# An embedding in plain fp32 on 96 partitions, an addition of outputs moved up, and a normalisation moved to VectorE

## The diff under test

The embedding keeps its weights and its inputs in plain fp32, one copy each, with `K1` at 96 partitions in place of 91: the rows from 91 on hold ones in the input and zeros in the weights. One product of 192 columns per position takes the place of the two. The copy by position is done by ScalarE for even chunks and by VectorE for odd ones, the ring of input chunks grows from 5 to 8, and ScalarE alone takes the product out of PSUM. In the second attention the turning of the outputs on TensorE comes ahead of `outputs` of the same pair, and their addition on VectorE ahead of `second` of the fourth pair. In the routing the normalisation goes from GpSimd to VectorE.

```diff
-        RING = 5
-        K1 = CH + 1
+        RING = 8
+        K1 = 96
...
-            wT = sb("wT", [K1, PATCH, 2, C], F32R)
+            wT = sb("wT", [K1, PATCH, C])
             xs = [sb(f"x_chunk{a}", [K1, CHUNK, N * PATCH]) for a in range(RING)]
-            high = [sb(f"x_high{s}", [K1, PATCH, GT], F32R) for s in range(2)]
-            low = [sb(f"x_low{s}", [K1, PATCH, GT], F32R) for s in range(2)]
+            spread = [sb(f"x_spread{s}", [K1, PATCH, GT]) for s in range(2)]
...
-                        whole = lambda: pe.matmul(psY[j % 2][0:r, 0:2 * C], high[s][:, p, at:at + r], wT[:, p, :, :],
-                                                  start=(p == 0), stop=(p == PATCH - 1))
-                        rest = lambda: pe.matmul(psY[j % 2][0:r, 0:C], low[s][:, p, at:at + r], wT[:, p, 0, :],
-                                                 start=False, stop=False)
...
+                        mm = pe.matmul(psY[j % 2][0:r, 0:C], spread[s][:, p, at:at + r], wT[:, p, :],
+                                       start=(p == 0), stop=(p == PATCH - 1))
...
-                def lower(c):
-                    dve.wait_ge(high_made, c + 1)
-                    dve.tensor_tensor(part_of(low, c), by_position(c), part_of(high, c).bitcast(F32), ALU.subtract)\
-                       .then_inc(low_made, 1)
...
+                def spread_out(c):
+                    dve.wait_ge(x_in[c % RING], 16 * (c // RING) + 16)
+                    if c >= 2 * PER:
+                        dve.wait_ge(y_done, Q3 * (c // PER - 1))
+                    dve.tensor_copy(part_of(spread, c), by_position(c)).then_inc(spread_made[1], 1)
...
                 def measure(j):
                     _, r = columns(j)
-                    dve.wait_ge(y_half, j + 1)
-                    dve.tensor_tensor(h_rows[0:r, j, :], psY[j % 2][0:r, 0:C], h_rows[0:r, j, :], ALU.add).then_inc(y_kept, 1)
...
-                    act.activation(h_rows[0:r, j, :], psY[j % 2][0:r, C:2 * C], ACT.Copy).then_inc(y_half, 1)
+                    act.activation(h_rows[0:r, j, :], psY[j % 2][0:r, 0:C], ACT.Copy).then_inc(y_kept, 1)
...
+                        if p == 3:
+                            turn_outputs(i, before)
                         late(p, outputs)
...
-                        if p == 3:
-                            turn_outputs(i, before)
...
                     for p in range(PAIRS):
-                        second(i, p)
                         if p == 3:
                             add_outputs(i, before, OJOB)
+                        second(i, p)
...
-                for j in range(RT):
-                    r = ROWS[j % Q3]
-                    pool.wait_ge(inverted, j // Q3 + 1)
-                    pool.tensor_scalar(x_rows[0:r, j, :], h_rows[0:r, j, :], moment[0:r, j, 0:1], inv[0:r, j:j + 1],
-                                       ALU.subtract, ALU.mult).then_inc(normed, 1)
...
                 def invert(g):
...
+                    dve.wait_ge(inverted, g + 1)
+                    for q in range(Q3):
+                        j, r = Q3 * g + q, ROWS[q]
+                        dve.tensor_scalar(x_rows[0:r, j, :], h_rows[0:r, j, :], moment[0:r, j, 0:1], inv[0:r, j:j + 1],
+                                          ALU.subtract, ALU.mult).then_inc(normed, 1)
```

More of the change, by code:

```diff
@@ L143, in embed @@
             x_in = [sem(f"x_in{a}") for a in range(RING)]
-            w_turned, wT_high_made, wT_made = sem("w_turned"), sem("wT_high_made"), sem("wT_made")
+            w_turned, wT_made = sem("w_turned"), [sem(f"wT_made{k}") for k in range(2)]
             const_made = sem("const_made")
-            high_made, low_made = sem("high_made"), sem("low_made")
-            y_done, y_half, y_kept = sem("y_done"), sem("y_half"), sem("y_kept")
+            spread_made = [sem(f"spread_made{k}") for k in range(2)]
+            y_done, y_kept = sem("y_done"), sem("y_kept")
             measured, moment_made, rooted, inverted = sem("measured"), sem("moment_made"), sem("rooted"), sem("inverted")
@@ L179, in _ @@
                     else:
-                        sp.wait_ge(low_made, c - RING + 1)
+                        sp.wait_ge(spread_made[(c - RING) % 2], (c - RING) // 2 + 1)
                     sp.dma_start(xs[c % RING][0:CH, :, :], x_d[CHUNK * c:CHUNK * c + CHUNK].rearrange("b c t -> c b t"))\
@@ L201, in _ @@
                     if k >= 2:
-                        pe.wait_ge(wT_made, k - 1)
+                        pe.wait_ge(wT_made[k % 2], k // 2)
                     for i in range(4):
@@ L211, in product @@
                     s = (j // Q3) % 2
-                    pe.wait_ge(low_made, PER * (j // Q3) + 2 + j % Q3)
+                    need = PER * (j // Q3) + 2 + j % Q3
+                    pe.wait_ge(spread_made[0], (need + 1) // 2)
+                    pe.wait_ge(spread_made[1], need // 2)
                     if j >= 2:
@@ L216, in product @@
                         if j == 0 and p % 2 == 0:
-                            pe.wait_ge(wT_made, p // 2 + 1)
-                        whole = lambda: pe.matmul(psY[j % 2][0:r, 0:2 * C], high[s][:, p, at:at + r], wT[:, p, :, :],
-                                                  start=(p == 0), stop=(p == PATCH - 1))
-                        rest = lambda: pe.matmul(psY[j % 2][0:r, 0:C], low[s][:, p, at:at + r], wT[:, p, 0, :],
-                                                 start=False, stop=False)
[L222 to L227, removed]
+                            pe.wait_ge(wT_made[(p // 2) % 2], p // 4 + 1)
+                        mm = pe.matmul(psY[j % 2][0:r, 0:C], spread[s][:, p, at:at + r], wT[:, p, :],
+                                       start=(p == 0), stop=(p == PATCH - 1))
                     mm.then_inc(y_done, 1)
@@ L250, in _, with keep_weights @@
                     dve.memset(xs[a][64:K1, :, :], 1.0).then_inc(padded, 1)
[L252 to L255, removed]
-                def lower(c):
-                    dve.wait_ge(high_made, c + 1)
-                    dve.tensor_tensor(part_of(low, c), by_position(c), part_of(high, c).bitcast(F32), ALU.subtract)\
-                       .then_inc(low_made, 1)
+                def keep_weights(k):
+                    dve.wait_ge(w_turned, k + 1)
+                    dve.tensor_copy(wT[:, 2 * k:2 * k + 2, :], two_weights(psW[k % 2])).then_inc(wT_made[1], 1)
+                def spread_out(c):
[3 more added lines that the diff above has]
+                    dve.tensor_copy(part_of(spread, c), by_position(c)).then_inc(spread_made[1], 1)
                 def measure(j):
                     _, r = columns(j)
-                    dve.wait_ge(y_half, j + 1)
-                    dve.tensor_tensor(h_rows[0:r, j, :], psY[j % 2][0:r, 0:C], h_rows[0:r, j, :], ALU.add).then_inc(y_kept, 1)
                     dve.wait_ge(y_kept, j + 1)
@@ L283, in top @@
                                       AX.X, ALU.max, apply_absolute_value=True).then_inc(x_maxed, 1)
[L285 to L288, removed]
+                for k in range(1, PATCH // 2, 2):
+                    keep_weights(k)
+                    if k % 4 == 3:
+                        spread_out(k // 2)
                 dve.wait_ge(const_made, 5)
@@ L293, in _ @@
                         for c in chunks_at(j):
-                            lower(c)
+                            if c % 2 == 1:
+                                spread_out(c)
                     if 1 <= j <= RT:
@@ L305, in _, with keep_weights, spread_out @@
             def _(act):
-                def round_weights(k):
+                def keep_weights(k):
                     act.wait_ge(w_turned, k + 1)
-                    act.activation(wT[:, 2 * k:2 * k + 2, 0, :], two_weights(psW[k % 2]), ACT.Copy).then_inc(wT_high_made, 1)
-                def round_(c):
+                    act.activation(wT[:, 2 * k:2 * k + 2, :], two_weights(psW[k % 2]), ACT.Copy).then_inc(wT_made[0], 1)
+                def spread_out(c):
                     act.wait_ge(x_in[c % RING], 16 * (c // RING) + 16)
@@ L313, in round_ @@
                         act.wait_ge(y_done, Q3 * (c // PER - 1))
-                    act.activation(part_of(high, c), by_position(c), ACT.Copy).then_inc(high_made, 1)
+                    act.activation(part_of(spread, c), by_position(c), ACT.Copy).then_inc(spread_made[0], 1)
                 def spill(j):
@@ L331, in keep @@
                                    psX[j % XS][0:CA, 0:256].rearrange("c (k p) -> c k p", k=2)[:, :, 0:r], ACT.Copy).then_inc(x_kept, 1)
[L333 to L336, removed]
+                for k in range(0, PATCH // 2, 2):
+                    keep_weights(k)
+                    if k % 4 == 2:
+                        spread_out(k // 2 - 1)
                 act.wait_ge(const_made, CONSTANTS)
@@ L342, in _ @@
                         for c in chunks_at(j):
-                            round_(c)
+                            if c % 2 == 0:
+                                spread_out(c)
```

## The program it belongs to

```python
patches = x[:, :, :46 * 16].reshape(64, 90, 46, 16).transpose(0, 2, 1, 3).reshape(64, 46, 90 * 16)
h = einsum("bnf,ef->bne", patches, W) + b            # embedding, W is 192 x 1440
h = h + attention0(layernorm(h))                     # 12 heads, softmax
h = h + experts0(layernorm(h))                       # 4 experts, the best one for each token
# attention1, for each pair of heads (q, k): maps of 46 x 46, four small mixings over heads, then values
h = h + attention1(layernorm(h))
h = h + experts1(layernorm(h))                       # 8 experts, the best two for each token
```

## Baseline

| | before |
|---|---|
| median of 3 runs | 1973.61 us |
| the profiled execution, its own time | 1975.46 us |
| its span in the trace | 1973.5 us |
| TensorE products busy | 1637.0 us (83%) |
| TensorE weight loads busy | 1258.0 us (64%) |
| VectorE busy | 988.9 us (50%) |
| ScalarE busy | 686.4 us (35%) |
| GpSimd busy | 253.8 us (13%) |

### Its profile

One profiled execution on the slowest core, in us unless ns is written; L12 is line 12 of the kernel. 1 busy time (PEld: TensorE's weight loads), 2 busy tenths in 40 slices (PEclk: granted clock), 3 DMA queues, 4 the chain that ended last, 5 costly groups with the idle time before them and its releaser, 6 DMA issues. The chain is left out here.

```text
span 1973.5 us, 27747 instructions
## 1 busy us (share of the span) xinstructions
PE 1637.0 (83%) x9017; PEld 1258.0 (64%) x9018; DVE 988.9 (50%) x2084; ACT 686.4 (35%) x1091; POOL 253.8 (13%) x294
## 2 busy tenths in 40 slices
PE   7999969999997089938998998999989624999990
PEld 6999856667766079825555555555555523999990
DVE  6555244544443133354767667667676533333333
ACT  6444222222223022143554555455545203222220
POOL 1111100000005400050000000000000447000045
PEclk9999987867775589959999999999999555999995
DMA  6231000000005111120000000000000492111123
GB/s 162 76 79 51 1 13 1 0 0 0 0 0 157 48 31 40 32 55 0 1 1 0 0 0 0 0 0 0 0 0 0 143 306 72 46 40 40 40 80 96
DMA packets 70883, 79.40 MB, mean 40 GB/s; under 512 B 7090, under 2 KB 60021, under 8 KB 70838
## 3 DMA queue, kind: packets, MB, share of 16 engines
q1 hardware_dynamic: 63928, 65.27, 11.7%
q0 software_dynamic: 6912, 13.58, 2.3%
HBM read 49.04 MB, written 29.79 MB: 40 GB/s over the span
## 5 line engine op out<-in xcount | busy, mean ns | idle before, releaser
L899 PE MATMUL a_ps_ring<-a_kmix,a_q_masked 102*92 102x368 f32 x768 | 267.0, 494 | 44.3 <-DVE h_rows L1132 30.9
L899 PEld LDWEIGHTS a_ps_ring<-a_kmix,a_q_masked 102*92 102x92 f32 x768 | 121.5, 166 | 153.0 <-issue 39.1
L1042 ACT ACTIVATE a_maps<-a_ps_ring 92x736 f32<-92x736 f32 x192 | 149.8, 780 | 170.0 <-PE a_ps_ring L899 170.0
L1085 DVE SCALAR_TENSOR_TENSOR a_mid<-a_maps,a_conv_wide,a_mid 92x368 f32<-92x368 f32 x336 | 200.9, 598 | 11.9
L218 PE MATMUL tok_ps_y<-tok_wT,tok_x_high 91*128 91x384 f32 (+1 forms) x384 | 205.0, 571 | 0.0
L1727 PE MATMUL ffn_ps_y<-ffn_w,ffn_hidT 128*128 x948 | 167.5, 327 | 3.2 <-DVE ffn_hidT L1796 3.2
L1770 ACT ACTIVATE ffn_hid<-ffn_ps_hid 128x768 f32<-128x768 f32 x79 | 64.1, 811 | 303.7 <-PE ffn_ps_hid L1710 303.7
L874 PE MATMUL a_ps_ring<-x_all,a_kmixT 96*96 (+3 forms) x512 | 164.9, 474 | 0.0
L1727 PEld LDWEIGHTS ffn_ps_y<-ffn_w,ffn_hidT 128*128 128x128 f32 x948 | 152.4, 190 | 3.8 <-issue 3.8
L220 PE MATMUL tok_ps_y<-tok_wT,tok_x_low 91*128 91x192 f32 (+1 forms) x384 | 135.2, 365 | 0.0
L259 DVE TENSOR_TENSOR tok_x_low<-tok_x_chunk,tok_x_high 91x1472 fp32r<-91x1472 f32 x32 | 87.4, 2744 | 90.0 <-ACT tok_x_high L314 90.0
(11 more groups left out here) (252 smaller groups left out, 2625.5 us busy)
## 6 DMA issues: line engine op xcount, KB each, us to landing
tok_x_chunk<-in_x SPq DMA_DIRECT2D x32, 517.5 KB, 4.2
ffn_x_tile<-ffn_sorted_x SPq DMA_DIRECT2D x79, 96.0 KB, 1.9
ffn_sorted_y<-ffn_y SPq DMA_DIRECT2D x79, 96.0 KB, 1.6
ffn_sorted_x<-zeros SPq DMA_DIRECT2D x1, 5088.0 KB, 16.1
ffn_sorted_y<-zeros SPq DMA_DIRECT2D x1, 5088.0 KB, 23.3
ffn_w<-in_L_ffn_W SPq DMA_DIRECT2D x2, 2304.0 KB
ffn_w<-in_L_ffn_W SPq DMA_DIRECT2D x8, 576.0 KB
ffn_sorted_x<-zeros SPq DMA_DIRECT2D x1, 2496.0 KB, 9.0
```

Source lines behind the costliest of these rows:

```text
L899: mm = pe.matmul(ring[job % 2][0:NN, j, 0:O1 * N], qm[:, p // 3, p % 3, b, :], kmix[:, p // 3, b, :, :], start=True, stop=True)
L1042: act.activation(maps[p % 2][:, 2 * bb:2 * bb + 2, :, :].rearrange("m j o n -> m j (o n)"), ring[job % 2][0:NN, :, 0:O1 * N], ACT.Relu).th ...
L1085: ins = dve.scalar_tensor_tensor(out=mid[p % 2][:, :, :], in0=m[:, :, o, :], scalar=const(p, W2 + o), in1=mid[p % 2][:, :, :], op0=ALU.mul ...
```

## Measured

The kernel now needs 7.4% less time.

The changed kernel takes 1837.36 us (median of four runs, 1819.61 to 1842.32) against 1981.95 us of four runs before (1967.44 to 1992.24): a ratio of 0.926, with a 95% interval of 0.916 to 0.936. The profiled execution took 1832.53 us, its span in the trace is 1830.6 us, 142.9 us less than the 1973.5 us of before.

| stage, us of the trace | before | after | difference |
|---|---|---|---|
| embedding, until the next stage's first turn of weights | 250.8 | 159.7 | -91.1 |
| first attention, until its last addition | 357.0 | 355.7 | -1.3 |
| first routing and loads, until the experts' first turn | 89.6 | 88.0 | -1.6 |
| first experts, normalisation, second attention's weights, until its first map | 221.1 | 222.3 | +1.2 |
| second attention, first map to last addition | 635.7 | 589.0 | -46.7 |

A forecast was written before the change was run, and what follows sets the result against it. The prediction took TensorE to bound the embedding and the second attention. From 1974 us it took 82 for the embedding and 26 for the second attention's waits, nothing for the routing: 1866 us, range 1842 to 1905.

The forecast's parts named there:

- 82 were forecast: Embedding: 384 positions at 0.325 us each take 125 us in place of 207, 82 us less.
- That the old stage stood at the lower level: Embedding: weight loads of 331 ns against 190 in the experts mean the lower clock level throughout the stage.
- The pace of the new product, 0.163 us an instruction from the experts: Embedding: the 192-column fp32 product runs as two instructions at the experts' 0.163 us each.
- its products follow one another without a gap: Embedding: TensorE is the bound, its products gapless from 20 to 240 us, so the pace per position counts.
- 0.54 us for every position: Embedding before the change: each of 384 positions takes 0.54 us for its pair of products, 207 us in all.
- the seven waits in the second attention were priced at their own length, with a discount (26 us of 30.9): Second attention: TensorE waits 30.9 us in seven waits for the outputs' addition; moving it ahead returns 26 us.
- The routing was counted as nothing: Routing: normalisation counted as 0 us, as TensorE's turns and scores need about as long per tile as GpSimd did.
- The rival, that the clock would stay down with the new product (2000 us): Embedding: lower clock stays, products take 259 us, 52 more than before, time 2000 us; chance of slower 0.11.

## Afterwards

### Why the prediction was right in kind and too small

The forecast was 1866 us, from 1842 to 1905; measured were 1837.36 us, faster than the whole range. Both stages and both directions came as forecast; three terms were mis-sized. The forecast took 108 us off, and the two traces lie 142.9 us apart. Of the 34.9 us between these, 20.7 are the second attention, 9.1 the embedding, and 5.1 stages that were counted as nothing.

- **The main cause: the embedding's products now run at the upper level of TensorE's clock (2.4 GHz) and no longer at the lower one (1.2 GHz).** That stage gave 91.1 us of the 142.9; 82 were forecast. With the changed kernel put back from 96 to 91 partitions and nothing else, the embedding ended 123.4 us later, which is 32.3 us later than in the kernel before, and the time was 1959.92 us (one run). That the old stage stood at the lower level was read rightly from weight loads of 331 ns against 190 ns in the experts, though the clock row printed full speed. The pace of the new product, 0.163 us an instruction from the experts, came out to the digit. But the forecast gave no reason why the clock would rise: it took over the experts' pace, and did not mention the five added partitions, without which that pace did not come. In this it was lucky.
- **The step "its products follow one another without a gap" failed.** TensorE was idle for 8.8 us of the 220.4 us of that stage: the turning of finished rows waited for GpSimd's normalised rows. With the old pair of products kept, but the subtraction and half of the copies taken off VectorE and ScalarE, 1.9 us of 11.1 us of such waits were left, and in the changed kernel there is no idle time between the products. So the stage gave 8.8 us of idle time, 79.8 us of work where 82 had been forecast, and 2.4 us by an earlier start of its products. The forecast had also taken 0.54 us for every position; that is the pace of tiles of 128 rows, and those of 112 rows took 0.51, some 4 us in all.
- **The step that failed most: the seven waits in the second attention were priced at their own length, with a discount (26 us of 30.9).** The stage gave 46.7 us. Each wait of 4.4 us also brought the clock down to its lower level, and the products behind it ran at about half speed: behind one of them four took 2.76 us for 1.48. With only the turning and the addition of the outputs moved up, the second attention of the kernel before became 46.7 us shorter, as much as with the whole change (1931.25 us for 1980.62). With the order left as it was and the wait filled with products that nobody needs, it became 14.8 us shorter, and the same four took 1.47 us. An eighth wait of 4.4 us at the same place, in the first round, was not counted at all. Of the 46.7 us, 17.2 are products that are no longer slow and 29.5 are less idle time.
- **The routing was counted as nothing**, and the two stretches that hold it lost 1.6 and 3.4 us. In the second of them TensorE waited 6.3 us for normalised rows, where it had waited 7.6. No run isolates this.
- **The rival, that the clock would stay down with the new product (2000 us), was real but did not come.** It does come on 91 partitions, where an instruction takes 0.320 us. Its price was too high: it made the stage 52 us longer than before, and on 91 partitions the stage was 32.3 us longer. The 0.337 us an instruction behind that price came from the projection's 4.04 us for 12, which run to the end of the last one and not from start to start.

Why the clock rose is settled only so far. The plain fp32 product on 91 partitions stayed at the lower level, and so did the old pair of float32r products on 96, without its subtraction, with VectorE busy a fifth of the time and no gap on TensorE (1905.54 us, its embedding 77.4 us longer than the changed kernel's). Padding the old pair alone gained nothing (1977.07 against 1980.62 us), though one tile of it did run at the upper level, until a wait of 5.07 us. So in these runs, each of these three made once, it took the padding and the plain product together to hold the upper level, and taking away the gaps and VectorE's load did not bring it about; what in them the chip responds to was not shown, and no other number of partitions was tried.

The Trainium skill, page "TensorE: Matmul & The Clock Gate", section "What's actually happening", describes the two levels and says that the lower one is the state from which activity releases the engine. The waits agree (a granted clock of 0.56 of full speed behind a wait of 4.41 us). The embedding on 91 partitions does not: it was busy 50.00 of 50 us and stayed at the lower level for some 250 us, and here the measurement decides. The Trainium skill, same page, section "Seeing it yourself", warns that the recorded changes of level are not reliable. This trace agrees that the clock row can mislead, with 183 instructions in 50 us once printed as 1.00 and once as 0.50; the changes that are recorded fit the pace of the products, and it is the time ahead of the first one that is misprinted.

### What to carry to other kernels

Check the clock of a stage by its pace and its weight loads against the same shape elsewhere in the trace, not by the granted clock alone. A dense stage can stand at the lower level without a gap: then try the number of partitions and the form of the product together, since here only both at once held the upper level. A short wait of TensorE can cost more than its length, so price it with the products behind it (2.1 us on average beside each wait of 4.4); where it cannot be moved away, filling it with unneeded products gave those 2.1 us back.

### What the runs showed of the hardware that was not expected

- Clock: TensorE busy without a gap on 91 partitions did not leave the lower level in 250 us; on 96 products of the same form did within the first 8 us of the stage (33 of them in 8.01 us, where 33 at 0.320 us would take 10.6, and then 0.163 us each). Timeline of TensorE, changed kernel:

```profile
18.20 8.01 PE L219 MATMUL tok_ps_y<-tok_wT,tok_x_spread 96*128 96x192 f32 x33
```

- VectorE's copy by position takes 1.48 us where its subtraction of the same 1472 elements took 2.74. But a normalisation on GpSimd that meets such a copy takes twice as long: six of the 24 met one and took 2.00 to 2.03 us, the others about 1.01. Timeline of the changed kernel, a tile of 128 rows alone and one of 112 rows beside a copy:

```profile
70.92 1.00 POOL L191 TENSOR_SCALAR tok_normed<-h_rows,tok_moment,tok_inv 128x192 f32<-128x192 f32 x1 [5.45 <-DVE tok_inv L268]
...
75.28 2.00 POOL L191 TENSOR_SCALAR tok_normed<-h_rows,tok_moment,tok_inv 112x192 f32<-112x192 f32 x1 [3.36 <-DVE tok_inv L268]
75.56 1.53 DVE L253 COPY tok_x_spread<-tok_x_chunk 96x1472 f32<-96x1472 f32 x1
```

The Trainium skill, page "SBUF — State Buffer", section "SBUF: two separate sides", says that GpSimd shares a pair of ports with VectorE in such copies, and that the one which starts first holds it for its whole instruction while the other is blocked. The trace agrees that one of them is delayed, 2.00 us beside a copy of 1.53 where it takes 1.00 alone, but not on which: GpSimd's instruction is recorded as starting 0.28 us ahead of the copy, and it is the one that took longer. In the kernel before a tile of 112 rows took 1.01 us. It cost no time here: TensorE waited for normalised rows only at the end of the stage, 2.3 us in all, where no copy ran any more.
